# Expert layer by token lists and in-memory sums, with divided contexts and a dense output projection

**Trace summary.** How to read it: one execution, slowest core, us unless ns; L and a number is a source line. 1 busy time by engine, 2 the same in 40 slices (tenths; PEclk the granted TensorE clock), 3 DMA queues, 4 the chain that set the end, 5 groups by cost and what they waited for, 6 DMA issues and landing times. The chain is left out here.

```text
span 2884.0 us, 52910 instructions
## 1 busy us (share of the span) xinstructions
PE 2418.1 (84%) x20034; PEld 1261.4 (44%) x20035; DVE 1890.5 (66%) x2468; ACT 1704.1 (59%) x3356; POOL 433.1 (15%) x520
## 2 busy tenths in 40 slices
PE   4699999727999999999999999995840799999930
PEld 2456666401222222222222222221640799999930
DVE  6688886328999999999999999980450222222226
ACT  4477775204888888888888888885110333333310
POOL 1122232130000000000000000000007111111146
PEclk8899999857999999999999999998865899999975
DMA  2022232287031030404022030003735111111136
GB/s 88 8 77 70 70 96 68 66 207 201 9 53 23 17 56 13 64 6 67 9 43 30 20 56 13 20 6 84 210 94 207 37 36 36 36 36 36 35 108 195
DMA packets 151643, 188.04 MB, mean 65 GB/s; under 512 B 14400, under 2 KB 121920, under 8 KB 151328
## 3 DMA queue, kind: packets, MB, share of 16 engines
q1 hardware_dynamic: 139344, 150.97, 20.9%
q0 software_dynamic: 12112, 34.49, 3.5%
HBM read 111.61 MB, written 73.40 MB: 64 GB/s over the span
## 5 line engine op out<-in xcount | busy, mean ns | idle before, releaser
L1058 DVE TENSOR_REDUCE part_max<-ps_scores 128x2 f32<-128x1024 f32 x1024 | 1205.7, 1221 | 145.2 <-PE ps_scores L966 117.7
L1042 ACT ACTIVATE probs<-ps_scores_t 128x512 f32<-128x512 f32 x2048 | 1106.6, 596 | 194.2 <-PE ps_scores_t L983 133.7
L983 PE MATMUL ps_scores_t<-q_stack,k_stack 99*32 99x512 bf16 (+1 forms) x8192 | 637.6, 384 | 13.6 <-DMA q_stack<-neg_max_rows 6.7
L996 PE MATMUL ps_ctx<-probs,v_tiles 128*32 128x512 f32 x4096 | 535.2, 596 | 8.4 <-ACT probs L1042 7.3
L966 PE MATMUL ps_scores<-k_stack,q_stack 64*128 64x512 bf16 x2048 | 379.4, 395 | 65.0 <-DMA q_stack<-scr_parts 44.0
L983 PEld LDWEIGHTS ps_scores_t<-q_stack,k_stack 99*32 99x32 bf16 (+1 forms) x8192 | 188.4, 96 | 470.8 <-ACT probs L1042 287.4
L1574 ACT ACTIVATE xn<-e_xt,expert_vec 128x128 f32<-128x128 f32 x142 | 57.3, 453 | 417.5 <-PE e_xt L1526 417.5
L1536 PEld LDWEIGHTS e_up<-xn 128*128 128x128 f32 x2272 | 266.3, 193 | 6.1 <-DVE xn L1609 1.4
L1536 PE MATMUL e_up<-xn 128*128 128x128 f32 x2272 | 266.9, 276 | 2.0 <-ACT xn L1574 2.0
L966 PEld LDWEIGHTS ps_scores<-k_stack,q_stack 64*128 64x128 bf16 x2048 | 95.5, 93 | 393.8 <-issue 228.2
L1548 PE MATMUL e_down<-expert_w,xn 128*128 x1136 | 256.8, 379 | 0.0
(11 more groups left out here) (201 smaller groups left out, 2112.7 us busy)
## 6 DMA issues: line engine op xcount, KB each, us to landing
expert_w<-in_W SPq DMA_DIRECT2D x16, 1024.0 KB, 14.1
scr_parts<-qk_parts SPq DMA_DIRECT2D x16, 768.0 KB, 6.5
k_stack<-scr_parts SPq DMA_DIRECT2D x96, 128.0 KB, 10.3
q_stack<-scr_parts SPq DMA_DIRECT2D x96, 128.0 KB, 10.8
scr_x_slots<-expert_zero_row SPq DMA_DIRECT2D x1, 9088.0 KB, 38.7
xn<-scr_x_slots SPq DMA_DIRECT2D x71, 128.0 KB, 2.0
scr_y_slots<-xn POOLq DMA_DIRECT2D x71, 128.0 KB, 2.9
scr_v_aug<-v_aug SPq DMA_DIRECT2D x16, 512.0 KB, 3.6
```

Of the source, the lines that this page charges most:

```text
L983: ins = pe.matmul(psS[c:c + COLS, n % 3, :], kst[all_rows(h), par, h, kt * P + c:kt * P + c + COLS], qst[all_rows(h), par, h, QW * qc:QW * ...
L996: ins = pe.matmul(psC[32 * h:32 * h + 32, :], vt[:, kt, 32 * h:32 * h + 32], pb[kt % 2][:, h, :], start=(kt == 0), stop=(kt == KT - 1))
L1042: act.activation(pb[kt % 2][:, h, :], psS[:, ring(w, kt, h) % 3, :], ACT.Exp, scale=DH ** -0.5).then_inc(S("ring_read"), 1)
L1058: v.tensor_reduce(pmx[:, 2 * p:2 * p + 2, a, c], psM[:, n % 2], AX.X, ALU.max).then_inc(S("max_read"), 1)
```

**Timings so far.**

| quantity | value |
|---|---|
| time, median of 3 runs | 2888.84 us (2886.16 to 2888.94) |
| profiled execution, its own time | 2885.61 us |
| its span in the trace | 2884.0 us |
| TensorE busy | 2418.1 us (84%) |
| VectorE busy | 1890.5 us (66%) |
| ScalarE busy | 1704.1 us (59%) |
| GpSimd busy | 433.1 us (15%) |
| stretch 1990 to 2021 us (into routing) | TensorE 4.63 us busy, DMA share 0.76 |
| stretch 2120 to 2147 us (end of routing) | TensorE 10.43 us, VectorE 15.68 us busy |
| `x_slots` zeroed in one DMA beside attention | 9088 KB, 38.7 us to landing |

**Computes.**

```python
attn = softmax(scores)                                   # 16 heads of 16
ctx = einsum('bhqk,bkhd->bqhd', attn, v).reshape(B, S, D)
x = x + ctx @ Wo
m = layernorm(x, ln2_g, ln2_b)
xt = m.reshape(-1, D)
probs = softmax(xt @ Wg, axis=-1)
wts, idx = top_k(probs, 2)
wts = wts / sum(wts, axis=-1)
h1 = gelu(einsum('td,edf->etf', xt, W1) + b1)            # F = 1024
ye = einsum('etf,efd->etd', h1, W2) + b2
moe_out = sum(wts * ye[idx], over the 2 chosen experts)
return x + moe_out                                       # then: outer x + layernorm(...)
```

**Modification.** Contexts are divided in attention by the new class `Contexts`, between windows, and 64 rows are stored for each window; the projection contracts over two full groups of 128 rows. Routing stores the normalised tokens once (`xn`), loads W2 between its chunks and chooses the experts chunk by chunk. At its end, 64 pairs of one-hot matrices (place in the tile; tile, times token number or times weight) are multiplied on TensorE, which yields for each slot its token and its weight. The scatter stage is gone. In the expert stage GpSimd fetches the rows of each tile by an indirect DMA, and adds the weighted results into `x_mid` in memory by a second, accumulating indirect DMA. The combining pass becomes `last_norm`, with no gathers; the outer x is loaded in the expert stage. `x_slots`, `y_slots` and the zeroing are gone.

```diff
+class Contexts:
...
+    def store(self, sp, w):
+        sp.wait_ge(self.copied, w + 1)
+        for h in range(4):
+            sp.dma_start(self.inv[32 * h:32 * h + 32, :], self.csb[32 * h + DH:32 * h + DH + 1, :]).then_inc(
+                self.sums_spread, 16)
+        sp.wait_ge(self.inverse, w + 1)
+        sp.dma_start(self.scr["inv"].rearrange("h (p t) -> (h p) t", p=32), self.inv[:]).then_inc(self.inv_stored, 16)
+        sp.wait_ge(self.inv_stored, 16 * w + 16)
+        for h in range(4):
+            sp.dma_start(self.inv_rows[32 * h:32 * h + DH, :], self.scr["inv"][h].partition_broadcast(DH)).then_inc(
+                self.inv_loaded, 16)
+        sp.wait_ge(self.divided, w + 1)
+        for h in range(4):
+            sp.dma_start(self.scr["ctx"][w, DH * h:DH * h + DH, :], self.csb[32 * h:32 * h + DH, :]).then_inc(
+                self.stored, 16)
+
+    def divide(self, pool, w):
+        pool.wait_ge(self.sums_spread, 64 * w + 64)
+        pool.tensor_tensor(self.inv[:], self.inv[:], self.mone[:], ALU.pow).then_inc(self.inverse, 1)
+        pool.wait_ge(self.inv_loaded, 64 * w + 64)
+        pool.tensor_tensor(self.csb[:], self.csb[:], self.inv_rows[:], ALU.mult).then_inc(self.divided, 1)
...
@@ route_phase, SyncE @@
+                for k in range(K):
+                    if k + 2 < K:
+                        sp.wait_ge(S("x_mid"), k + 1)
+                        if k + 2 == K - 1:
+                            sp.wait_ge(contexts.stored, 64 * NWIN)
+                        load_ctx(k + 2, range(GROUPS))
+                    sp.wait_ge(S("x_mid"), k + 1)
+                    sp.dma_start(xout[k], xm[k % 3][:]).then_inc(S(f"x_stored{k % 3}"), 16)
+                    sp.wait_ge(S("norm"), k + 1)
+                    sp.dma_start(nout[k], n_tile[k % 2][:]).then_inc(S(f"n_stored{k % 2}"), 16)
+                    load_w2(k)
...
@@ route_phase, VectorE, ScalarE and TensorE, end @@
+                for r in range(PIECES):
...
+                    for i in range(PIECE):
+                        k, n = divmod(PIECE * r + i, N)
+                        v.tensor_scalar(at_tile[r % 2][:, i, 0:NT], tile_at[:], start[:, k, n:n + 1],
+                                        after_id[:, n:n + 1], ALU.is_equal, ALU.mult)
+                        ins = v.tensor_scalar(at_place[r % 2][:, i, :], iota[:], place[:, k, n:n + 1], None,
+                                              ALU.is_equal)
+                    ins.then_inc(S("one_hot"), 1)
...
+                        ins = pe.matmul(slots, at_place[r % 2][:, i, :], at_tile[r % 2][:, i, :],
+                                        start=(r == 0 and i == 0), stop=(r == PIECES - 1 and i == PIECE - 1))
...
@@ expert_phase @@
             @block.sync
             def _(sp):
...
-                load(0)
-                with sp.Fori(1, NT) as j:
-                    load(j)
+                sp.dma_start(x1[:], scr["X1"].rearrange("b t d -> (b t) d").rearrange("(p n) d -> p n d", p=P)
+                             ).then_inc(pre.x1_loaded, 16)
 
             @block.gpsimd
             def _(pool):
+                def fetch(j):
+                    wait(pool, S("x_turned"), j)
+                    pool.indirect_dma_start(xs[:], None, scr["xn"], bass.IndirectOffsetOnAxis(
+                        ap=token[:, j:j + 1], axis=0)).then_inc(S("x_slots"), 16)
+
+                def spread(j):
+                    pool.wait_ge(S("y"), j + 1)
+                    pool.indirect_dma_start(scr["x_mid"], bass.IndirectOffsetOnAxis(ap=target[:, j:j + 1], axis=0),
+                                            y[j % 2][:], None, compute_op=ALU.add).then_inc(S("y_added"), 16)
...
-                with pool.Fori(0, NT) as j:
-                    pool.wait_ge(S("y"), j + 1)
-                    pool.dma_start(yout[j], y[:]).then_inc(S("y_stored"), 16)
-                pool.wait_ge(S("y_stored"), 16 * NT)
+                fetch(1)
+                for j in range(NT):
+                    if j + 2 < NT:
+                        fetch(j + 2)
+                    if j > 0:
+                        pool.wait_ge(S("y_added"), 16 * j)
+                        pool.nop().then_inc(S("y_free"), 1)
+                    spread(j)
+                pool.wait_ge(S("y_added"), 16 * NT)
...
@@ expert_phase, VectorE @@
-                    wait(v, S("y_stored"), 16 * j)
+                    v.tensor_copy(part[par][:], at(share, j))
                     v.wait_ge(S("down"), j + 1)
-                    v.tensor_tensor(y[:], psD[par][:, 0:C], b2[:, e, :], ALU.add).then_inc(S("y"), 1)
+                    v.tensor_tensor(y0[par][:], psD[par][:, 0:C], b2[:, e, :], ALU.add)
+                    v.drain()
+                    v.wait_ge(S("y_free"), j + 1)
+                    v.tensor_scalar(y[par][:], y0[par][:], part[par][:], None, ALU.mult).then_inc(S("y"), 1)
...
@@ last_norm, SyncE @@
+                for n in range(NS):
+                    sp.dma_start(xm[:, part(n), :], xin[:, part(n), :]).then_inc(S(f"loaded{n}"), 16)
                 for n in range(NS):
                     sp.wait_ge(S("done"), n + 1)
+                    sp.dma_start(dst[:, part(n), :], x1[:, part(n), :]).then_inc(S("stored"), 16)
```

More of the change, by code:

```diff
@@ L832, with __init__, sb, clear @@
 TURN_KT = KT - AHEAD + 1
-def attention_phase(nc, scr, beside):
+class Contexts:
+    def __init__(self, nc, ctx, scr):
+        def sb(name, shape):
+            return ctx.enter_context(nc.sbuf_tensor("ctx_" + name, shape, F32))
+        self.scr = scr
+        self.csb = sb("sums", [P, QW])
+        self.inv_rows = sb("inv_rows", [P, QW])
+        self.inv = sb("inv", [P, QW // 32])
+        self.mone = sb("minus_one", [P, QW // 32])
+        self.copied = nc.alloc_semaphore("ctx_copied")
+        self.sums_spread = nc.alloc_semaphore("ctx_sums_spread")
+        self.inverse = nc.alloc_semaphore("ctx_inverse")
+        self.inv_stored = nc.alloc_semaphore("ctx_inv_stored")
+        self.inv_loaded = nc.alloc_semaphore("ctx_inv_loaded")
+        self.divided = nc.alloc_semaphore("ctx_divided")
+        self.stored = nc.alloc_semaphore("ctx_stored")
+    def clear(self, pool):
+        pool.memset(self.inv_rows[:], 1.0)
+        pool.memset(self.mone[:], -1.0)
+        pool.drain()
+    def store(self, sp, w):
[18 more added lines that the diff above has]
+        pool.tensor_tensor(self.csb[:], self.csb[:], self.inv_rows[:], ALU.mult).then_inc(self.divided, 1)
+def attention_phase(nc, scr, beside, out):
     with ExitStack() as ctx:
@@ L933, in unit @@
                     for qc in range(3):
+                        if 4 * u + qc > 0:
+                            out.store(sp, 4 * u + qc - 1)
                         neg_max(4 * u + qc + 1)
+                    out.store(sp, 4 * u + 2)
                     if nxt:
@@ L1103, in neg_max @@
                     pool.tensor_tensor(nmp[:, 2], nmr[:], nmp[:, 1], ALU.subtract).then_inc(S("neg_max_parts"), 1)
[L1105 to L1109, removed]
-                neg_max(0)
[L1112 to L1115, removed]
+                neg_max(0)
+                neg_max(1)
+                for w in range(NWIN - 1):
+                    out.divide(pool, w)
+                    if w + 2 < NWIN:
+                        neg_max(w + 2)
 E_ = 8
@@ L1122, with route_phase @@
 NT = 2 * N + E_ - 1
-def route_phase(nc, w, vec, scr, xn, slot, wts, eid):
+def route_phase(nc, w, pre, scr, contexts, route, w2):
     with ExitStack() as ctx:
@@ L1148, in route_phase @@
         mhalf = sb("minus_half", [P, NQ])
[L1149 to L1158, removed]
+        iota_i = sb("iota_i", [P, P], I32)
+        iota = sb("iota", [P, P])
+        tile_at = sb("tile_at", [P, NT])
+        part_i = sb("part_i", [P, N], I32)
+        after_id = sb("after_id", [P, N])
+        per_id = sb("per_id", [P, N])
+        spare = sb("spare", [P, 1])
+        cx = [sb(f"ctx{b}", [P, CH, QW]) for b in range(2)]
+        xm = [sb(f"x_mid{b}", [P, NQ, C]) for b in range(3)]
+        st = sb("stats", [P, NQ, 6])
+        mv = [sb(f"mean_var{b}", [P, NQ, 2]) for b in range(2)]
+        rs = [sb(f"rstd{b}", [P, NQ]) for b in range(2)]
+        n_tile = [sb(f"n_tile{b}", [P, NQ, C]) for b in range(2)]
         mT = sb("mT", [P, CH, W])
@@ L1179, in route_phase @@
[L1179 to L1186, removed]
@@ L1187, in route_phase @@
-        hin = scr["h1"].rearrange("b (c q p) d -> b c p q d", q=NQ, p=P)
-        xout = scr["x_mid"].rearrange("b (c q p) d -> b c p q d", q=NQ, p=P)
-        NC = T // W
+        off = sb("first", [P, E_])
+        gap = sb("gap", [P, N])
+        wts = sb("weights", [P, 2, N])
+        sf = sb("slot_f", [P, 2, N])
+        place = sb("place", [P, 2, N])
+        start = sb("tile_start", [P, 2, N])
+        ROUND = 1.5 * 2 ** 23 * P
+        tot, cum, tmp = (sb(n, [P, N, E_]) for n in ("tot", "cum", "tmp"))
@@ new lines, in route_phase @@
+        tl = sb("tiles", [P, E_, N])
+        ee = sb("ends", [P, NT, E_ - 1])
```

(179 more changed lines are left out.)

339 lines of the change are left out of this document (126 added, 213 removed).

**Forecast.** TensorE was taken to limit the expert stage before the change, a loop through GpSimd after it. From 2889 us, gains of 147 and a loss of 260 gave 3002 us, slower, 8 times in 10 between 2900 and 3110.

**Outcome.** Change in run time: +10.2%.

| quantity | before | after |
|---|---|---|
| time, median | 2887.82 us (2886.16 to 2888.94, 4 runs) | 3182.14 us (3179.93 to 3184.44, 4 runs) |
| ratio to before | | 1.1017, 95% interval 1.1001 to 1.1032 |
| span of the profiled execution | 2884.0 us | 3182.7 us |
| TensorE busy | 2418.1 us | 2631.1 us |
| GpSimd busy | 433.1 us | 556.4 us |

The kernel became 10% slower. The spans differ by 298.7 us, and the four stages behind RWKV account for all of it. Behind each stretch stand its length, the busy time of TensorE, its weight loads, VectorE, ScalarE and GpSimd, then the granted TensorE clock (1.00 is 2.4 GHz, 0.50 is 1.2 GHz), the DMA share and GB/s.

What follows compares the result with a forecast made beforehand.

Steps and rivals of the forecast that it cites:

- ring of waits through GpSimd: Expert stage: fetch(j+3) follows spread(j), which waits for down(j); a tile takes 11.0 us instead of 7.3, about 260 us more.
- the gains: Scatter, combining and startup savings, less the cost of the one-hot products: near 147 us together.
- the fetch landed: Expert-stage loop: the fetch takes 3.7 us at most from issue to landing; 2 us in the strongest faster case.
- the spread's issue: Expert-stage loop, on GpSimd: 0.94 us, the scatter stretch's mean, and up to 0.8 more beside VectorE's copy.
- down 3.62: Expert-stage loop: TensorE's second matmul group takes 3.62 us in each tile, as in the kernel before.
- Routing with the scatter: Scatter saves about 87 us, startup without the sums about 20; one-hot products cost about 15 net; routing's 99 us loop stays.
- the last pass: Combining stretch: about 55 us go, since 8 MB at 196 GB/s still need 43 us and some latency.
- The accumulating in memory: Expert stage: the accumulating transfer ahead of the fetch in the queue could add to the loop; no size given.

**Why the prediction was wrong.**

The prediction had the right direction and the right ring of waits through GpSimd, and the wrong size: 3002 us forecast with 2900 to 3110, 3182 us measured. By the traces, the expert stage grew by 429 us where 260 were forecast, and attention by 40 where nothing was; the gains were 23 us larger than forecast.

- Main cause of the outcome: in the expert stage GpSimd issues the fetch of a tile's rows only after the spread of an earlier tile's result, and that waits for TensorE's down, while the next down stands behind the transposes of the fetched rows. A tile took 13.2 us instead of 7.23. With the fetch issued one tile earlier, and both indirect transfers kept, a tile took 7.23 us and the kernel 2764.7 us instead of 3182.1: this place in the order cost 417 us, more than the whole loss of 294 us. The fetch is issued 0.30 us behind the spread, some 10 us after its buffer came free, so the order holds it.
- The ring at the full clock was predicted at 11.0 us for a tile. It was 11.05 us, in a run that kept TensorE busy in its wait. That the two agree so closely is partly luck, since errors of its terms cancelled: the fetch landed in 2.8 us (3.7 was taken as the bound), and GpSimd began 0.28 us behind the result and not 0.65; against that the spread's issue took 1.85 to 2.2 us beside VectorE's copy (forecast 0.94 and up to 0.8 more), and from the start of the transposes to down it was 0.94 us and not 0.4.
- The step that failed: "down 3.62", the time put for the second matmul group in the ring, taken from the kernel before, where it never stood behind a wait. In the ring TensorE waits 2.8 us on the mean for the fetch in each tile, and down took 5.96 us on the mean of all tiles; in a typical tile it took 6.36 us at a granted clock of 0.58, where up behind it ran at 1.00. Eleven unused matmuls in the wait brought down back to 3.72 us and the kernel from 3182 to 3034 us. The lower clock cost 148 us, a part of the 417 us above, and the prediction had nothing for it. The Trainium skill, "TensorE: Matmul & The Clock Gate", section "HAM oscillation — how this bites in real kernels", describes the same pattern, with somewhat longer waits for a DMA between short bursts of matmuls: every wait puts the clock back to 1.2 GHz. The trace agrees for 64 of 68 tiles, where down took 5.2 to 6.5 us; in the other 4 it took 3.7 us at the full clock behind waits of 2.6 to 2.7 us. An estimate with every down at half the clock adds 3.62 us for a tile, some 250 us; the runs show 2.19 us for a tile.
- The second step that failed: attention was given no cost. The division's chain of transfers shares SyncE's queue with the loads of q and k, and GpSimd with the maxima; at six changes of head group, windows of 40.7 to 42.4 us became 48.2 to 50.3 us, 44 us from the first copy of the contexts to the last (40 us by the stretches above). Without the division attention's last copy came 43.7 us sooner. Moving the chain ahead of the loads recovered only 5 us, because the maxima then waited behind the loads. What of the chain weighs most, the queue or GpSimd's order, was not separated.
- The gains were a little larger than forecast: 170 us for 147. Routing with the scatter went from 253 to 155 us (98 for 92), the last pass from 108 to 36 us (72 for 55), since its loads and stores ran at 235 GB/s and not at the 196 taken.
- The accumulating in memory was named as a possible addition. With a plain store in its place the kernel took 3141.7 us in one run, so it is worth 40 us at most; 28 us of them are shorter downs, 394.9 us busy instead of 422.9.

The sum, by the stages of the two traces: +429 experts, +40 attention, -98 routing, -72 last pass, which is +299 us.

**What to carry to other kernels.**

When a transfer that feeds an engine is put on the queue that also carries that engine's results, write down the ring that this closes, and count it before counting gains: a fetch that needs no result must be issued ahead of the wait for one. When the ring makes TensorE wait, do not carry its matmul times over from a trace in which it never waited; look for the granted clock behind waits of that length, and count those matmuls at up to twice their time; 5.96 us instead of 3.62 was the mean here. A chain of small dependent transfers laid beside a busy stage is not free because its engines are idle: ask which queue and which in-order engine it shares with something that the stage needs.

**What the runs showed of the hardware.**

- In the kernel after, TensorE waited 2.5 to 3.9 us for a DMA before 68 downs. 56 of these took 5.9 to 6.5 us (one of them at a granted clock of 0.58), 8 took 5.2 to 5.4 us and 4 took 3.7 us, at 1.00. The four stood behind waits of 2.6 to 2.7 us, as many of the slow ones did, so the length of the wait alone does not decide, and no run here shows what does. In the 8, the transposes right behind the wait still ran at the full clock (0.44 us, against 0.69 in the 56), so the clock fell only after TensorE had started again. It came back while TensorE worked: all ups together were busy 267.3 us, and 266.9 in the kernel before. With unused matmuls that left waits of 0.2 to 1.4 us in the same place, 65 of 68 downs took 3.7 us, and three, behind waits of 1.1 to 1.3 us, took 5.4.
- An indirect DMA's issue on GpSimd took 0.99 us alone and 1.85 us when VectorE's 1.23 us copy of 128x2048 fp32 began within it; it ended 0.1 us behind that copy (2606.97 and 2606.85 us). In the run with the plain store one spread was clear of the copy and took 0.99 us, and the fetch behind it, which overlapped the copy, took 1.57 us. The Trainium skill, "SBUF — State Buffer", section "SBUF: two separate sides", says that GpSimd cannot write the descriptors while VectorE runs such a copy; the trace agrees.
- An indirect transfer that adds 128 rows of 1 KB in memory landed in 4.1 us, and a plain one in 3.3 us.
